# One target node for each 64 slots of the build, and the node table stationary in the mean passes, in a four-layer graph network

### Which function is being tuned?

```python
# L0, twice: h = relu(segment_sum(h[src], dst) @ W_rel + b + h @ W_root)
# L1, twice ("mean"):
h_q   = leaky_relu(h @ Qw.T + Qb)
h_agg = segment_sum(h_q[src] * w[:, None], dst)
wsum  = segment_sum(w, dst)
h_agg = safediv(h_agg, wsum[:, None])
h_new = leaky_relu(concatenate([h, h_agg], axis=1) @ Ww.T + Wb)
h     = safediv(h_new, norm(h_new))
# L2: two sums over src with degree factors;  L3: a message for each edge, averaged over dst
```

### What does the change do?

Build: a window is still two partition halves and 128 slots, but now of one node number in each half, with 64 slots a node (`CAP`): a window holds node n of the block in partitions 0 to 63 and node n+64 in 64 to 127. The one-hot of the column number shrinks from 98 to 50 columns, a VectorE batch covers 16 windows instead of 8, and the three weight products are made by one instruction instead of three. A window's three matmuls of 128 rows become six of 64 rows, the two halves into two PSUM banks. ScalarE copies 392 columns in one instruction where it took two of 196. The search for first edges is done in two levels, once for all. The weight sums come from VectorE (`wsums`). `w_d` is stored in quads of four target blocks, in runs of 128 fp32.

Mean passes: 64 columns of the table are the loaded weights, and 512 columns (a quad of target blocks) of `w_d` stream past. Source blocks alternate between the two halves of TensorE's columns, PSUM partitions 0 to 63 and 64 to 127. The sum comes out transposed; ScalarE copies it and TensorE turns it back, adding the two halves, with `ident2`.

```diff
-W = 2
-WPB = P // W
+CAP = 64
+HALVES = P // CAP
+WPB = P // HALVES
...
-CW = BLOCKS * W
-WG, OCT = 4, 8
+CW = BLOCKS + 1
+WG, OCT = 4, 16
...
-        w_d = dram("w_d", [BLOCKS, P, LINE])
+        w_d = dram("w_d", [QUADS, P, BLOCKS, QUAD * P])
...
-                sp.dma_start(w_d[b], w_line[:, b % 2, :]).then_inc(line_stored[b % 2], 16)
+                g, t = divmod(b, QUAD)
+                sp.dma_start(w_d[g, :, :, t * P:(t + 1) * P], w_line[:, b % 2, :].rearrange("p (k n) -> p k n", n=P))\
+                    .then_inc(line_stored[b % 2], 16)
...
-                to = [paired(hot_c[:, o % HOTS, :, k, :]) for k in range(4)]
-                v.tensor_tensor(to[0], ramp(iota_c[:, :], CW), spread(column2, CW), ALU.is_equal)\
+                ones_of = hot_c[:, o % HOTS, 0:OCT, :]
+                products = hot_c[:, o % HOTS, OCT:, :]
+                v.tensor_tensor(paired(ones_of), ramp(iota_c[:, :], CW), spread(column2, CW), ALU.is_equal)\
                     .then_inc(columns_made, 1)
                 v.tensor_tensor(paired(hot_s[:, o % HOTS, :, :]), ramp(iota_s[:, :], P), spread(low2, P),
                                 ALU.is_equal)
                 dve.wait_ge(columns_made, o + 1)
-                for k in range(3):
-                    ins = v.tensor_tensor(to[1 + k], to[0], spread(parts[k], CW), ALU.mult)
-                ins.then_inc(hots_made, 1)
+                v.tensor_tensor(products.rearrange("p (a k) n -> p a k n", k=3),
+                                ones_of.unsqueeze(2).to_broadcast([P, OCT, 3, CW]),
+                                parts.unsqueeze(2).to_broadcast([P, 3 * OCT, CW // 2, 2]), ALU.mult)\
+                    .then_inc(hots_made, 1)
...
                 for m, line in enumerate((a_line, w_line)):
-                    to = line[:, b % 2, :].rearrange("p (k n) -> p k n", n=P)[:, :, i * WG * W:(i + 1) * WG * W]\
-                        .rearrange("p k (a w d) -> p a w k d", a=2, w=2)
-                    for a in range(2):
-                        ins = nc.scalar.copy(to[:, a], of[:, a, :, m])
+                    to = line[:, b % 2, :].rearrange("p (k h n) -> p h n k", n=WPB, h=HALVES)
+                    ins = nc.scalar.copy(to[:, :, i * WG:(i + 1) * WG, :], of[:, :, :, m, 0:BLOCKS])
...
-                    mm(to, s, cols[:, 0:2, :].rearrange("p a n -> p (a n)"), start=k % 2 == 0, stop=True,
-                       skip_group_check=True)
-                    mm(to[:, CW:], s, cols[:, 2, :], start=False, stop=True, skip_group_check=True)
-                    last = mm(to[:, CW:], s, cols[:, 3, :], start=False, stop=True, skip_group_check=True)
+                    slots_of = [slice(h * CAP, (h + 1) * CAP) for h in range(HALVES)]
+                    to = [bank(g % PSETS * 2 + h)[:, k * 2 * CW:(k + 1) * 2 * CW] for h in range(HALVES)]
+                    for h, rows_of in enumerate(slots_of):
+                        mm(to[h], hot_s[rows_of, o, j, :], hot_c[rows_of, o, j:OCT + 3 * j + 1:OCT + 2 * j, :],
+                           start=k == 0, stop=True, skip_group_check=True)
+                    for part in (1, 2):
+                        for h, rows_of in enumerate(slots_of):
+                            last = mm(to[h][:, CW:], hot_s[rows_of, o, j, :], hot_c[rows_of, o, OCT + 3 * j + part, :],
+                                      start=False, stop=True, skip_group_check=True)
...
+            for n in range(2 * QUADS):
+                g = n % QUADS
+                cols = quad_blocks(g) * P
+                for j in range(PIECES):
+                    i = n * PIECES + j
+                    if i >= W_SLOTS:
+                        sp.wait_ge(w_used, i - W_SLOTS + 1)
+                    sp.dma_start(w_pieces[:, i % W_SLOTS, :].rearrange("p (d s) -> p d s", d=PIECE)[:, :, 0:cols],
+                                 w_d[g, :, j * PIECE:(j + 1) * PIECE, 0:cols]).then_inc(w_here[i % W_SLOTS], 16)
...
+                    act.wait_ge(w_used, PIECES * (n + 1))
+                    if n >= 2:
+                        act.wait_ge(sums_turned, n - 1)
+                    cols = quad_blocks(g) * P
+                    nc.scalar.copy(sums_t[:, n % 2, 0:cols], bank(6 + n % 2)[:, 0:cols]).then_inc(sums_laid, 1)
...
+            def turn_sums(n):
+                pe.wait_ge(sums_laid, n + 1)
+                for t in range(quad_blocks(n % QUADS)):
+                    last = mm(bank(6 + n % 2)[:, t * D:(t + 1) * D], sums_t[:, n % 2, t * P:(t + 1) * P], ident2[:, :],
+                              start=True, stop=True)
+                last.then_inc(sums_turned, 1)
...
+            for p in (MEAN1, MEAN2):
+                table = y64(LAYER[p] - 1)
+                pe.wait_ge(dense_out, CHUNKS * LAYER[p])
+                for g in range(QUADS):
...
+                    for j in range(PIECES):
+                        i = n * PIECES + j
+                        pe.wait_ge(w_here[i % W_SLOTS], 16 * (i // W_SLOTS + 1))
+                        for d in range(PIECE):
+                            s = j * PIECE + d
+                            half = slice(s % 2 * D, (s % 2 + 1) * D)
+                            last = mm(bank(6 + n % 2)[half, 0:cols], table[:, s * D:(s + 1) * D],
+                                      w_pieces[:, i % W_SLOTS, d * QUAD * P:d * QUAD * P + cols],
+                                      start=s < 2, stop=s >= BLOCKS - 2)
+                        last.then_inc(w_used, 1)
```

More of the change, by code:

```diff
@@ L39 @@
 assert BK >= BLOCKS and P * BLOCKS <= PAD_NODE < P * 64
-W = 2
-WPB = P // W
+CAP = 64
+HALVES = P // CAP
+WPB = P // HALVES
 NWIN = BLOCKS * WPB
 WCH = -(-NWIN // P)
-CW = BLOCKS * W
-WG, OCT = 4, 8
+PAIRS = WCH * HALVES
+CW = BLOCKS + 1
+WG, OCT = 4, 16
+FINE = 64
+HALF_ROWS = -(-N_EDGES // CAP)
+COARSE = -(-(HALF_ROWS + 2) // FINE)
+SOON = 6
 GROUPS_W = NWIN // WG
@@ L57 @@
 QUADS = -(-BLOCKS // QUAD)
+assert TCH == QUADS
 PIECE = 7
 PIECES = BLOCKS // PIECE
-STREAMS, PIECE_SLOTS = 4, 14
-assert NWIN % WG == 0 and P % WG == 0 and 2 * BLOCKS * W * 2 <= BANK
+STREAMS, PIECE_SLOTS, W_SLOTS = 4, 14, 7
+assert NWIN % OCT == 0 and WPB % WG == 0 and CW % 2 == 0 and WG * 2 * CW <= BANK and HALVES == 2
 MATS = ["c1_rel", "c1_root", "c2_rel", "c2_root", "q0", "wa0", "wb0", "q1", "wa1", "wb1",
@@ L276, in build @@
         in_firsts, in_nodes, in_weights = sem("in_firsts"), sem("in_nodes"), sem("in_weights")
+        coarse_found, fine_fetched = sem("coarse_found"), [sem(f"fine_fetched{s}") for s in range(2)]
         iotas, consts, build_step = sem("iotas"), sem("consts"), sem("build_step")
@@ L330, in build @@
         piece_used, quad_taken = sem("piece_used"), sem("quad_taken")
+        w_here = [sem(f"w_here{s}") for s in range(W_SLOTS)]
+        w_used, sums_laid, sums_turned, sums_taken = (
+            sem("w_used"), sem("sums_laid"), sem("sums_turned"), sem("sums_taken"))
         ends_loaded, edge_ready, counts_read = sem("ends_loaded"), sem("edge_ready"), sem("counts_read")
@@ L379, in gpsimd_build, with fine_lines @@
             iota(tile_iota[:, :], [[P, TCH]], 1)
-            for c in range(WCH):
-                pool.wait_ge(rows_found, c + 1)
+            def fine_lines(b0, b1, which):
+                for b in range(b0, b1):
+                    pool.indirect_dma_start(
+                        fine[:, b, :], None, firsts_in,
+                        bass.IndirectOffsetOnAxis(coarse_i[:, b:b + 1], 0)).then_inc(fine_fetched[which], 16)
+            pool.wait_ge(coarse_found, 1)
+            fine_lines(0, SOON, 0)
+            for c in range(WCH):
+                if c == SOON // HALVES:
+                    fine_lines(SOON, PAIRS, 1)
+                    pool.wait_ge(rows_found, 2)
+                elif c == 0:
+                    pool.wait_ge(rows_found, 1)
                 if c >= FETCHES:
@@ L384, in gpsimd_build @@
                 for j in range(2):
[L385 to L388, removed]
+                    for h in range(HALVES):
+                        b = c * HALVES + h
+                        pool.indirect_dma_start(
+                            fetch[:, c % FETCHES, j, h, :, :].rearrange("p k e -> p (k e)"), None, halves_in,
+                            bass.IndirectOffsetOnAxis(row_of[:, b, j:j + 1], 0)
+                        ).then_inc(fetched[c % FETCHES], 16)
         def vector_build(dve):
@@ L405, in shape @@
                 to = shape_w[:, c % 2]
[L406 to L409, removed]
+                of = node_no[:, c * HALVES:(c + 1) * HALVES].unsqueeze(2).to_broadcast([P, HALVES, CAP])
+                dve.wait_ge(fetched[c % FETCHES], 32 * HALVES * (c // FETCHES + 1))
@@ L410, in shape @@
+                step(v.tensor_tensor(mask[:, :, :], one[:, :, 1, :], of, ALU.is_equal))
                 for k in range(2):
[L411 to L415, removed]
@@ L416, in shape @@
-                v.tensor_scalar(d_half, two[:, 1, :], 1, None, ALU.arith_shift_right)
-                step(v.tensor_scalar(d_low, two[:, 1, :], W - 1, None, ALU.bitwise_and))
```

(169 more changed lines are left out.)

159 lines of the change are left out of this document (85 added, 74 removed).

### What did one profiled run look like?

The page is one execution under the profiler, slowest core; times in us unless marked ns, Lnnn a source line. Parts: engine busy times, 40 slices in busy tenths (PEclk is TensorE's granted clock), DMA queues, the critical chain, the costliest instruction groups (busy, mean ns, idle before and its releaser), DMA issues.

```text
span 8485.5 us, 127348 instructions
## 1 busy us (share of the span) xinstructions
PE 7352.6 (87%) x43660; PEld 6353.0 (75%) x43661; DVE 3207.4 (38%) x8845; ACT 1895.0 (22%) x7527; POOL 1656.2 (20%) x1750
## 2 busy tenths in 40 slices
PE   5666668899999999999988888888888888888887
PEld 5555556689999999999986666666666666666665
DVE  9999976641000001111122333333333333333334
ACT  6666656520000000000001111111111111111111
POOL 0000000000000000000003333334333333333332
PEclk9999989997555555555695555555555555555555
DMA  4555558886433334443561111111111111111112
GB/s 191 217 221 217 221 207 288 280 297 263 160 152 152 137 146 162 156 158 155 195 251 39 41 41 41 41 41 41 41 41 41 41 41 41 42 43 41 41 41 31
DMA packets 242640, 1059.29 MB, mean 125 GB/s; under 512 B 55684, under 2 KB 136196, under 8 KB 204294
## 3 DMA queue, kind: packets, MB, share of 16 engines
q1 hardware_dynamic: 184198, 984.99, 30.9%
q0 software_dynamic: 58112, 69.58, 3.7%
HBM read 733.93 MB, written 320.48 MB: 124 GB/s over the span
## 4 chain that ended last, share of the span: by engine, by line
PE 71%; DVE 17%; another core or an unknown queue 5%; ACT 4%; issue 3%; DMA 0%; DVEq 0%; SPq 0%; ACTq 0%
PE acc L1865 28%; PE acc L860 12%; PE acc L852 11%; PE acc L866 8%; PE acc L853 8%; DVE hot_c L460 7%; ACT stream L1563 3%; DVE hot_s L456 3%; PE acc L1910 2%; DVE hot_c L454 2%; PE acc L637 1%; DVE hot L787 1%; PE acc L676 1%; PE acc L675 1%
## 5 line engine op out<-in xcount | busy, mean ns | idle before, releaser
L1865 PE MATMUL acc<-tab,stream 128*128 128x65 f32 (+1 forms) x14406 | 2396.9, 354 | 7.9 <-DVE r L1628 4.8
L1865 PEld LDWEIGHTS acc<-tab,stream 128*128 128x128 f32 (+1 forms) x14406 | 2373.9, 247 | 25.2 <-issue 11.8
L729 POOL DMA_INDIRECT ring<-table,idx_ring x1664 | 1574.8, 946 | 3014.6 <-ACT idx_ring L739 2543.5
L860 PEld LDWEIGHTS acc<-e,hT 65*128 65x128 f32 x3328 | 835.5, 312 | 793.9 <-issue 702.9
L860 PE MATMUL acc<-e,hT 65*128 65x64 f32 x3328 | 1145.7, 448 | 243.6 <-issue 183.6
L852 PE MATMUL acc<-ident,ring 128*64 128x128 f32 x3328 | 1137.9, 446 | 93.1 <-DVE hot L787 61.9
L866 PE MATMUL acc<-msg,hot 128*128 128x65 f32 x3328 | 1061.6, 423 | 149.4 <-DVE msg L805 103.2
L763 ACT ACTIVATE hT<-acc 64x128 f32<-64x128 f32 x1664 | 449.3, 270 | 3179.0 <-PE acc L853 2689.3
L805 DVE TENSOR_SCALAR msg<-acc 128x64 f32<-128x64 f32 x1664 | 373.1, 224 | 2046.5 <-PE acc L860 1452.7
L853 PE MATMUL acc<-wide,q_now 128*64 128x128 f32 x3328 | 1054.1, 420 | 0.0
L866 PEld LDWEIGHTS acc<-msg,hot 128*128 128x128 f32 x3328 | 894.8, 329 | 189.9 <-DVE msg L805 137.3
(11 more groups left out here) (206 smaller groups left out, 5557.5 us busy)
## 6 DMA issues: line engine op xcount, KB each, us to landing
stream<-w_d SPq DMA_DIRECT2D x98, 3136.0 KB, 10.2
w_d<-w_line SPq DMA_DIRECT2D x49, 3136.0 KB, 14.2
stream<-a_d SPq DMA_DIRECT2D x98, 1568.0 KB, 7.7
wide<-low_d SPq DMA_DIRECT2D x208, 512.0 KB, 3.6
a_d<-a_line SPq DMA_DIRECT2D x49, 1568.0 KB, 5.2
at_d<-stream SPq DMA_DIRECT2D x49, 1536.0 KB, 10.8
stream<-at_d SPq DMA_DIRECT2D x84, 896.0 KB, 6.8
ring<-table,idx_ring POOLq DMA_INDIRECT x1664
```

What stands on the lines that cost most here:

```text
L729: pool.indirect_dma_start(ring[:, s, t, 0:D], None, table, bass.IndirectOffsetOnAxis(idx_ring[:, s, t:t + 1], 0)).then_inc(gathered[s], 16)
L860: mm(bank(2 + u % 2)[:, 0:D], hT[:, u % 2, :], e2[:, :], start=True, stop=True).then_inc(msg_sums, 1)
L1865: last = mm(bank(6 + n % 2)[:, 0:columns], line[:, s * P:(s + 1) * P], table[:, s, :], start=s == 0, stop=s == BLOCKS - 1)
```

### What were the times without the change?

| | |
|---|---|
| Time, median of 3 | 8481.89 us (8475.52 to 8493.92) |
| Profiled execution | 8487.42 us, span 8485.5 us |
| TensorE matmul busy | 7352.6 us (87%) |
| TensorE weight load busy | 6353.0 us (75%) |
| VectorE busy | 3207.4 us (38%) |
| ScalarE busy | 1895.0 us (22%) |
| Build | about 0 to 1215 us |
| CONV1, CONV2 | to 1778, to 2055 us |
| MEAN1, MEAN2 | to 3113, to 4160 us |
| BY_SRC, edge stage | to 4430, to the end |

### What was predicted before the run?

DMA was to bound the mean passes (2105 to 960 us) and possibly the build (1215 to 965): 8482 - 1145 - 250 = 7090 us, with some friction 7130, range 6930 to 7380.

### Faster or slower?

The edit saved 5.6% of the run time.

The changed kernel takes 8008.72 us (median of 8, 8000.15 to 8026.22) against 8484.42 us for the kernel before (8475.52 to 8509.61): ratio 0.9437, 95% interval 0.9423 to 0.945. It is 476 us faster, and the prediction was 7130 us, 6930 to 7380. The profiled execution took 8014.72 us, its span is 8012.9 us.

A forecast was written before the change was run, and what follows sets the result against it.

The forecast's parts named there:

- the term for ScalarE in the build: Build: ScalarE makes 784x2 copies of 392 columns at 0.45 us each, about 710 us, 740 with the rest.
- the 40 us of start: Build: the start, which takes the DMA estimate of 925 us to a build of 965.
- its friction: Whole sum: some friction in build and mean passes, taking 7090 us to the likeliest 7130.
- VectorE's share in the build: Build: VectorE's elements go from 4160 for 8 windows to 5248 for 16, 0.63 of the work, about 735 us.
- The DMA term of the build: Build: w_d store in 512-byte runs at 220 GB/s, 715 us, plus 210 for a_d: 925 us.
- The mean passes: MEAN1 and MEAN2: 512-column matmuls at 2.4 GHz leave DMA as limit; 960 us for 2105, minus 1145.
- The rival that was named: Mean passes' halves in turn at 1.2 GHz, 2100 us, and 512-byte stores stretching build to 1450: 8720 us; slower 0.02.

### Why was the prediction wrong?

**The main cause: ScalarE's copies in the build write single elements, and that takes about 3 ns an element where elements in a row take 1.** The prediction had the build fall by 250 us; it grew by 844. The changed build copies PSUM into the adjacency lines with the source block innermost, so that every element is written 128 elements from the one before. A pair of 392-column copies, 784 elements a partition, starts every 2.40 us (the single durations, which overlap, are 1985 ns in bf16 and 1207 ns in fp32). ScalarE is busy for 1911 of 2060 us, TensorE waits 1176 us for it, and the build takes 2017 us where it took 1173. With nothing but the order of these copies changed, so that four neighbours are written in a row, a pair that need not wait starts every 0.76 us, the build takes 1141 us and the kernel 7121.55 us instead of 8008.72. The other way round, single-element order put into the kernel before lengthens its build from 1173 to 1945 us and the kernel from 8440.39 to 9197.35 us. With the distance varied over 128, 127, 126, 120, 112, 96 and 80 elements the copies took 1.92 to 2.20 us (bf16) and 1.17 to 1.27 us (fp32), and at distance 1 about 0.6 us, with PSUM read in the same way. So it is neither a power of two, nor the size of the instruction, nor the reading side.

**The step that failed** is the term for ScalarE in the build: a copy of 196 columns took 0.30 us and one of 512 took 0.54, so one of 392 was put at 0.45 us, about 710 us in all. That left VectorE and the DMA engines to set the build. The term scaled by the number of columns from two copies that both write neighbours: the kernel before wrote pairs (two target nodes side by side), the 512-column copy of CONV1 a whole run. The diff changes the innermost dimension of the copy from the pair to the source block, and that was there to read: with one target node in a half, the pair is gone. The term should have been 1880 us (a pair of copies each 2.40 us, 784 times). With the 30 us of ScalarE's other work and the 40 us of start that the prediction allowed, the build would have been put at about 1950 us and the sum, without its friction, at 8482 - 1145 + 735 = 8072 us. For copies that write neighbours the term was good: with the order put right ScalarE is busy for 643 us of the build, where 740 were forecast.

**VectorE's share in the build** was right: 735 us were forecast, 732 were measured. It no longer sets the stage.

**The DMA term of the build** was too high. 925 us were forecast, 715 of them for the weight store in 512-byte runs at 220 GB/s. With the copies put right the DMA engines were busy 0.70 of 1138 us, 797 us, and with whole lines stored instead 0.58 of 1090, 632 us. The 165 us between them are the price of the runs for 157 MB. An estimate from these shares: all traffic of the build with whole lines moves at 232/0.58 = 400 GB/s, which makes 393 us for the store, so 512-byte runs go at 157/(393+165), about 280 GB/s.

**The mean passes** were right in mechanism and better in size: 824 us from 2138, where 960 from 2105 were forecast: at the least 415 us a pass for the DMA engines, and 65 for pass ends. They do end at the DMA engines (share 1.01 in the first pass), but those gave 406 GB/s, and a pass took 412 us with its end. TensorE's clock went from 0.53, its 1.2 GHz level, while it was mostly loading 128x128 fp32 weights, to 0.95, near its 2.4 GHz level, while it streams 512 columns. The two column halves run side by side: with neighbouring matmuls in the same half the two passes take 1175 us, and the kernel 8352.48. One record each 0.43 us there is 0.86 us a matmul, as the forecast had it (0.85) from a row of another stage. The Trainium skill, TensorEngine Tiling (Array Packing), section "Key Properties", says that different tiles can load weights and multiply in parallel; the trace agrees, with two fp32 weight loads each 0.43 us where the same half allowed one.

**The rival that was named**, halves in turn at the low clock with stores that stretch the build to 1450 us, did not come about in either part. The build grew for another reason, which had no place in the range. The kernel with the copy order put right takes 7121.55 us, close to the forecast 7130. That is luck, by two errors that cancel: its build saves 32 us (1173 to 1141) where 250 were forecast, and its mean passes 1312 us (2138 to 826) where 1145 were.

**Open:** in the build with the copies put right no engine is full (VectorE 706, ScalarE 643, TensorE 635 of 1138 us, DMA 0.70). TensorE has gaps that the profile puts down to nothing; storing whole lines took only 50 us off the build. Its granted clock there is 0.69, against 0.90 in the build before; whether that lengthens the build or only follows from the gaps was not tested. The doubled number of matmuls was not tried by itself. Nor is it shown how much of the gain in the mean passes is the clock and how much the smaller number of weight loads.

### What carries over to other kernels?

When a change alters what is innermost in an access pattern, price the copy again by what it writes side by side, not by its number of columns: keep at least a pair of neighbours in a row on the written side, even if PSUM is then read in strides. Where durations overlap in the trace, price a copy by the time from one start to the next. Put the narrow fp32 operand in as weights and stream the wide one in 512 columns, in alternate column halves if the narrow one has 64; then ask the DMA engines whether they can feed it.

### What did the runs show of the hardware?

- ScalarE, fp32 PSUM to SBUF, a copy of 392 columns to bf16 and one to fp32: a pair starts every 2.40 us if each element is written alone, every 0.76 us in runs of four. That is 3.1 ns an element against 1.0. The durations in the trace, which overlap, are 1985 and 1207 ns against 574 and 586. Reading PSUM in strides of 400 bytes cost nothing that shows: with PSUM read in a row and the lines written in a row a pair started every 0.76 us. Single bf16 elements are dearer than single fp32 ones: the fp32 copy starts 1.43 us after the bf16 one, the next bf16 copy 0.96 us after that. Why was not tested.
- Pairs were enough: in the kernel before, the groups by form had 358 ns (bf16) and 381 ns (fp32) for 196 columns written in pairs, and 1404 and 865 ns for the same columns written singly. By the starts, a group of 784 elements took 0.86 us in pairs where ScalarE did not wait; written singly, it took 2.43 us (1908 us of ScalarE for 784 groups). The Trainium skill, SBUF — State Buffer, section "Door 1: The DMA port swizzle", says that SBUF has 16-byte lines, needs two hits to a line for the full rate, and that crossing to a new line costs. The pairs agree with it, at 0.86 us a group against 2.43.
- In MEAN1, 157 MB of weights loaded by one DMA queue in pieces of 14 KB a partition, the core's DMA engines moved 406 GB/s at a share of 1.01.
